# FFN and z of a super-tile one body later, beside its own scan, in a fused Mamba-2 and FFN layer

**Profile.** One profiled execution on the slowest core, in us unless ns is written; L12 is line 12 of the kernel. 1 busy time (PEld: TensorE's weight loads), 2 busy tenths in 40 slices (PEclk: granted clock), 3 DMA queues, 4 the chain that ended last, 5 costly groups with the idle time before them and its releaser, 6 DMA issues.

```text
span 887.5 us, 14490 instructions
## 1 busy us (share of the span) xinstructions
PE 792.7 (89%) x5300; PEld 550.4 (62%) x5369; DVE 611.6 (69%) x975; ACT 535.8 (60%) x1029; POOL 285.1 (32%) x329
## 2 busy tenths in 40 slices
PE   0969979999899989999899989999899988998785
PEld 0458856667566856667566856667566865667333
DVE  6536746886668857886668857886768847776655
ACT  0455277754867467754867467754867467754762
POOL 4351132502442132502442132502442132403432
PEclk9989999999999999999999999999999999999967
DMA  4172200030102120030102120030102110030000
GB/s 152 49 247 47 32 25 1 8 55 26 49 7 37 23 72 1 9 56 27 48 7 38 22 72 1 9 55 26 49 6 36 24 48 1 9 55 26 25 1 24
DMA packets 33526, 33.42 MB, mean 38 GB/s; under 512 B 11312, under 2 KB 28464, under 8 KB 33072
## 3 DMA queue, kind: packets, MB, share of 16 engines
q1 hardware_dynamic: 33456, 32.50, 15.8%
HBM read 23.81 MB, written 8.68 MB: 37 GB/s over the span
## 4 chain that ended last, share of the span: by engine, by line
PE 76%; DVE 7%; ACT 5%; issue 4%; DMA 3%; another core or an unknown queue 1%; POOL 1%; SPq 0%; DVEq 0%; ACTq 0%; POOLq 0%
PE ps L558 33%; PE ps L580 17%; PE ps L618 9%; PE ps L599 4%; PE ps L749 4%; PE ps L757 3%; ACT lm L913 2%; DMA spline_w<-wv 1%; PE ps L626 1%; DVE y L1074 1%; DVE xnt_l L1097 1%; ACT lm L915 1%; PE ps L571 1%; PE ps L518 1%
## 5 line engine op out<-in xcount | busy, mean ns | idle before, releaser
L913 ACT ACTIVATE lm<-ps 128x512 f32<-128x512 f32 x256 | 151.7, 592 | 129.8 <-PE ps L599 83.4
L385 DVE TENSOR_TENSOR lm<-lm,gm 128x512 f32<-128x512 f32 x200 | 145.0, 729 | 103.4 <-ACT lm L915 103.4
L915 ACT ACTIVATE lm<-lm 128x512 f32<-128x512 f32 x256 | 161.8, 632 | 8.0
L618 PE MATMUL ps<-lm,xpad 128*32 128x128 f32 x2048 | 110.6, 291 | 26.3 <-DVE y L1074 16.4
L1086 DVE SCALAR_TENSOR_TENSOR acc<-pre,cw,acc 128x512 f32<-128x512 f32 x144 | 121.6, 845 | 9.6 <-ACT halo L868 9.5
L580 PE MATMUL ps<-wdn,inter 128*128 128x256 f32 x512 | 121.7, 380 | 0.4
L827 ACT ACTIVATE th<-ps 128x512 f32<-128x512 f32 x96 | 57.0, 594 | 94.3 <-PE ps L558 92.9
L558 PE MATMUL ps<-xnt_h,wgu_h 128*128 128x512 f32 x256 | 111.5, 436 | 0.1
L385 POOL TENSOR_TENSOR lm<-lm,gm 128x512 f32<-128x512 f32 x56 | 73.6, 1315 | 116.5 <-ACT lm L915 116.5
L618 PEld LDWEIGHTS ps<-lm,xpad 128*32 128x32 f32 x2048 | 42.4, 109 | 106.1 <-issue 74.3
L580 PEld LDWEIGHTS ps<-wdn,inter 128*128 128x128 f32 x512 | 96.8, 190 | 14.1 <-issue 1.4
(11 more groups left out here) (177 smaller groups left out, 1275.3 us busy)
## 6 DMA issues: line engine op xcount, KB each, us to landing
e_sb<-e_rows SPq DMA_DIRECT2D x64, 128.0 KB, 5.0
xin<-in_hidden_states SPq DMA_DIRECT2D x16, 256.0 KB, 3.9
res<-in_hidden_states SPq DMA_DIRECT2D x16, 256.0 KB, 3.2
out<-res SPq DMA_DIRECT2D x16, 256.0 KB, 2.3
spline_w<-wv SPq DMA_DIRECT2D x3, 1032.0 KB, 8.7
segl<-a_parts SPq DMA_DIRECT2D x96, 8.0 KB
segr<-a_parts SPq DMA_DIRECT2D x96, 8.0 KB
raw_in<-in_in_proj_w SPq DMA_DIRECT2D x1, 1376.0 KB, 6.6
```

Of the source, the lines that this page charges most:

```text
L385: return eng.tensor_tensor(slot, slot, gm[:, k // G, :].unsqueeze(1).broadcast_to([P, 4, P]), ALU.mult)
L618: last = nc.tensor.matmul(py[32 * j:32 * j + 32, (g // 2) * P:(g // 2 + 1) * P], xpad[:, q % 2, head(g, j), :], lm[:, k % 4, j * P:(j + 1) ...
L913: nc.scalar.activation(slot, pseg[k % 2][:], ACT.Relu).then_inc(sm["seg_read"], 1)
L915: nc.scalar.activation(slot, slot, ACT.Exp, scale=-1.0).then_inc(sm["l_ready"], 1)
```

**Old kernel.**

| | before |
|---|---|
| median of 3 runs | 883.98 us (883.48 to 885.02) |
| the profiled execution's own time, and its span | 889.32 us, 887.5 us |
| TensorE busy, mean granted clock | 792.7 us (89% of the span), 0.973 |
| VectorE, ScalarE, GpSimd busy | 611.6, 535.8, 285.1 us |
| TensorE's share of the chain that ended last | 76% |
| DMA | 33.42 MB, mean 38 GB/s |

**Task.**

```python
gate, hBC, dt = split(xn @ in_proj_w.T, [512, 1280])     # z; x, B and C; 32 heads
xs, B, C = split(silu(causal_conv4(hBC)), [512, 640])
dt = clip(softplus(dt + dt_bias), 0, 100);  A = -exp(A_log)
# a scan over the sequence, in chunks: Y_diag = (C B^T * exp(segsum(A dt))) (x dt); states carried; Y_off = C state
y  = rmsnorm((Y_diag + Y_off + D * xs) * silu(gate)) * norm_w
mamba = y @ out_proj_w.T
gate_w, up_w, down_w = [catmull_rom(cp) for cp in (gate_cp, up_cp, down_cp)]     # 1024x256, 1024x256, 256x1024
ffn = (silu(xn @ gate_w.T) * (xn @ up_w.T)) @ down_w.T
```

**Patch.** FFN and z of super-tile s move from body s to body s + 1. So body 0 (`FIRST`) has only the x, B and C projections and the weights, bodies 1 to 7 (`SECOND`, then `MID`) have the projections of s with the FFN and z of s - 1, and body 8 (`LAST`) has FFN and z beside its scan. For that the normalized transposes `xnt_h` and `xnt_l` get two buffers. Bodies of the kind `MID` begin with two z products. The scan's rows come in two halves, each with its own semaphore, so the number of row transfers doubles. The three spline products are made one by one between the x projections, and the third FFN weight is loaded and transposed in body 1. The FFN part of the output is added to the residual in slot 5 of the body after, and the output is stored after that. The row pattern goes from GpSimd to ScalarE, the basis is made in five parts, and the output projection's weight is loaded and scaled in place.

```diff
+FILL = {
+    FIRST: {0: ("T", 0), 1: ("DT", 0), **dict(enumerate([
+        ("SP", 0), ("PAT", 0), ("X", 0), ("X", 1), ("SP", 1), ("X", 2), ("X", 3), ("C", 0), ("SP", 2), ("X", 4), ("C", 1),
+        ("X", 5), ("W", "gate"), ("C", 4), ("C", 5), ("W", "up"), ("C", 2), ("C", 3)], 4))},
+    SECOND: {1: ("T", 0), 3: ("GU", 0), 4: ("DT", 0), 6: ("W", "down"), 7: ("X", 0), 9: ("GU", 1), 10: ("DN", 0), 12: ("X", 1),
+             13: ("GU", 2), 14: ("Z", 0), 15: ("DN", 1), 16: ("X", 2), 18: ("Z", 1), 19: ("X", 3), 21: ("GU", 3),
+             20: ("Z", 2), 22: ("DN", 2), 23: ("X", 4), 25: ("GU", 4), 27: ("X", 5), 28: ("DN", 3), 29: ("Z", 3)},
+    MID: {0: ("Z", 0), 1: ("Z", 1), 2: ("T", 0), 4: ("DT", 0), 5: ("GU", 0), 7: ("X", 0), 9: ("GU", 1), 10: ("DN", 0),
+          12: ("X", 1), 13: ("GU", 2), 15: ("DN", 1), 16: ("X", 2), 18: ("Z", 2), 19: ("X", 3), 21: ("GU", 3),
+          22: ("DN", 2), 23: ("X", 4), 25: ("GU", 4), 27: ("X", 5), 28: ("DN", 3), 29: ("Z", 3)},
+    LAST: {1: ("Z", 0), 3: ("GU", 0), 5: ("Z", 1), 7: ("GU", 1), 9: ("DN", 0), 10: ("Z", 2), 11: ("GU", 2), 13: ("DN", 1),
+           14: ("GU", 3), 16: ("DN", 2), 17: ("Z", 3), 18: ("GU", 4), 20: ("DN", 3), 21: ("GU", 5), 23: ("DN", 4),
+           24: ("GU", 6), 26: ("DN", 5), 27: ("GU", 7), 29: ("DN", 6), 30: ("DN", 7)}}
...
+PE_TAIL = [("YD", 30), ("GU", 5), ("YD", 31), ("DN", 4), ("GU", 6), ("CB", 0), ("BT", 0), ("OUT", 0), ("DN", 5),
+           ("GU", 7), ("OUT", 1), ("DN", 6), ("OUT", 2), ("SS", 0), ("ET", 0), ("DN", 7), ("DD", 0), ("OUT", 3),
+           ("XT", 0)]
...
-        xnt_h, xnt_l = sb("xnt_h", [P, KT, ST], F32R), sb("xnt_l", [P, KT, ST], F32R)
+        xnt_h = [sb(f"xnt_h{b}", [P, KT, ST], F32R) for b in range(2)]
+        xnt_l = [sb(f"xnt_l{b}", [P, KT, ST], F32R) for b in range(2)]
...
+            store_w("gate")
+            load_w("gate")
             load_x(1)
-            spread(0)
...
+            store_w("up")
+            store_parts(0)
+            load_w("up")
+            load_rows(0, 0)
+            store_w("down")
+            load_e(0)
+            load_w("down")
+            load_rows(0, 1)
+            for s in range(1, NST):
+                if s < NST - 1:
+                    load_x(s + 1)
+                store_parts(s)
+                load_rows(s, 0)
+                load_e(s)
+                load_rows(s, 1)
                 store(s - 1)
                 load_res(s)
-            spread(NST - 1)
...
+                if k in (0, HALF * G):
+                    pe.wait_ge(sm["ld_rows1" if k else "ld_rows0"], 16 * N_SEG * (r + 1))
                 if k == 0:
-                    pe.wait_ge(sm["ld_rows"], 16 * N_SEG * (r + 1))
...
+                        if k == RESIDUAL_SLOT and r:
+                            residual(r - 1)
```

More of the change, by code:

```diff
@@ L56, with kind_of @@
[L56 to L61, removed]
+FIRST, SECOND, MID, LAST = "first", "second", "mid", "last"
+def kind_of(s):
+    return {0: FIRST, 1: SECOND, NST: LAST}.get(s, MID)
+FILL = {
[11 more added lines that the diff above has]
+           24: ("GU", 6), 26: ("DN", 5), 27: ("GU", 7), 29: ("DN", 6), 30: ("DN", 7)}}
@@ L62 @@
+SLOTS = {FIRST: max(FILL[FIRST]) + 1, SECOND: NQ * G, MID: NQ * G, LAST: NQ * G}
+NOTHING = (None, 0)
+KINDS = ("gate", "up", "down")
+DT_SLOT = {FIRST: 1, SECOND: 4, MID: 4}
+LOG_SLOT = {FIRST: 5, SECOND: 7, MID: 7}
+SCAN_SLOT = {FIRST: 8, SECOND: 13, MID: 13}
+DECAY_SLOT = {FIRST: 9, SECOND: 15, MID: 15}
+SPLIT_SLOT = 15
+STAT_SLOT = {FIRST: 13, SECOND: 18, MID: 18}
+NORM_SLOT = {FIRST: 17, SECOND: 24, MID: 24}
 RESIDUAL_SLOT = 5
@@ L118, in m_by_dve, with pj_index, pj_bank, pj_total @@
     return sum(i not in POOL_M for i in range(k + 1))
[L121 to L137, removed]
-    by_act = kind in BY_ACT
[L140 to L154, removed]
+def pj_index(s, kind, j):
+    return PJ[kind_of(s)].index((kind, j))
+def pj_bank(s, kind, j):
+    return pj_index(s, kind, j) % PJ_BANKS[kind_of(s)]
+def pj_total(s):
+    return sum(len(PJ[kind_of(i)]) for i in range(s))
+def pj_freed(order, by_act):
+    return sum((k in BY_ACT) == by_act for k, _ in order)
+def pj_freed_total(s, by_act):
+    return sum(pj_freed(PJ[kind_of(i)], by_act) for i in range(s))
+def pj_count(s, kind, j):
+    by_act = kind in BY_ACT
+    return pj_freed_total(s, by_act) + pj_freed(PJ[kind_of(s)][:pj_index(s, kind, j) + 1], by_act)
+def pj_made(s, kind, j):
+    return pj_total(s) + pj_index(s, kind, j) + 1
+def tanh_index(s, kind, j):
+    return TANH[kind_of(s)].index((kind, j))
+def tanh_made(s, kind, j):
+    orders = [[t for t in TANH[kind_of(i)] if t[0] != "C"] for i in range(s + 1)]
+    return sum(len(o) for o in orders[:s]) + orders[s].index((kind, j)) + 1
+def u_made(s, j):
+    return CB * s + [i for kind, i in TANH[kind_of(s)] if kind == "C"].index(j) + 1
 def cols(q):
@@ L302, in mamba_ffn_kernel @@
             pcoef = sb("pcoef", [P, 3, 2, 4, RPP], c=early)
-            pcoef_t = sb("pcoef_t", [P, 3, P], c=early)
-            wv = [sb(f"wv{i}", [P, RPP, SEG], c=early) for i in range(3)]
-        segl = sb("segl", [P, 4, 2, ST], BF16)
+            wv = {i: sb(f"wv{i}", [P, RPP, SEG], c=early) for i in (1, 2, 0)}
         lm = sb("lm", [P, XB, 4 * P])
-        y = sb("y", [P, XB, ST])
         tt = sb("tt", [P, 2, NQ, HEADS])
@@ L326, in mamba_ffn_kernel, with w_bank @@
                  "up": raw_in[:, :, :].rearrange("p a b -> p (a b)")[:, 0:NSAMP // P],
-                 "down": wv[0][:, :, :].rearrange("p a b -> p (a b)")[:, 0:NSAMP // P]}
-        KINDS = ("gate", "up", "down")
+                 "down": gz[:, :, :].rearrange("p a b -> p (a b)")}
         W_BANKS = (6, 7, 0, 1)
+        def w_bank(n):
+            return psum[n % 2 if n >= W_FIRST["down"] else W_BANKS[n % len(W_BANKS)]]
         def weight_parts(kind, parts, ps):
@@ L422, in _ @@
                     sp.wait_ge(sm["in_low"], 1)
+                elif kind == "down":
+                    sp.wait_ge(sm["w_trans"], W_FIRST["up"])
                 wide = FFN if kind == "down" else HID
@@ L497, in _ @@
                              stop=True).then_inc(sm["place_psum"], 1)
[L499 to L508, removed]
-                    for n in range(SPLINE_UNITS):
-                        m = SPLINE_UNITS * i + n
-                        if m >= len(W_BANKS):
-                            i0, n0 = divmod(m - len(W_BANKS), SPLINE_UNITS)
-                            if n0 == SPLINE_UNITS - 1:
-                                pe.wait_ge(sm["spline_dve"], i0 + 1)
-                            else:
-                                pe.wait_ge(sm["spline_act"], (SPLINE_UNITS - 1) * i0 + n0 + 1)
-                        rows, c0, c1 = spline_unit(n)
-                        nc.tensor.matmul(psum[W_BANKS[m % len(W_BANKS)]][:, 0:c1 - c0], pcoef_t[rows, i, :],
-                                         basis[rows, c0:c1], start=True, stop=True).then_inc(sm["spline_psum"], 1)
@@ new lines, in spline @@
+            def spline(i):
+                if i == 0:
+                    pe.wait_ge(sm["poly_ready"], 1)
+                    for t in range(3):
+                        last = nc.tensor.transpose(psum[W_BANKS[0]][:, t * P:(t + 1) * P],
+                                                   pcoef[:, t, :, :, :].rearrange("p a b c -> p (a b c)"), ident[:])
+                    last.then_inc(sm["poly_t"], 1)
+                    pe.wait_ge(sm["poly_t_ready"], 1)
+                for n in range(SPLINE_UNITS):
+                    m = SPLINE_UNITS * i + n
+                    if i == 0:
+                        pe.wait_ge(sm["basis_ready"], min(n + 1, BASIS_PARTS - 1) if n < SPLINE_UNITS - 1 else BASIS_PARTS)
+                    if m >= len(W_BANKS):
+                        i0, n0 = divmod(m - len(W_BANKS), SPLINE_UNITS)
+                        if n0 == SPLINE_UNITS - 1:
+                            pe.wait_ge(sm["spline_dve"], i0 + 1)
+                        else:
+                            pe.wait_ge(sm["spline_act"], (SPLINE_UNITS - 1) * i0 + n0 + 1)
+                    rows, c0, c1 = spline_unit(n)
+                    nc.tensor.matmul(psum[W_BANKS[m % len(W_BANKS)]][:, 0:c1 - c0], pcoef_t[rows, i, :],
+                                     basis[rows, c0:c1], start=True, stop=True).then_inc(sm["spline_psum"], 1)
@@ L530, in weights @@
                         continue
-                    nb = len(W_BANKS)
-                    if n >= nb:
-                        whole = W_GROUPS[n - nb][0] == "down"
-                        pe.wait_ge(sm["w_high" if whole else "w_low"], n - nb + 1)
+                    first = W_FIRST["down"]
+                    if n >= first + 2:
+                        pe.wait_ge(sm["w_high"], n - 1)
+                    elif n >= first:
+                        pe.wait_ge(sm["w_low"], first)
+                    elif n >= len(W_BANKS):
+                        pe.wait_ge(sm["w_low"], n - len(W_BANKS) + 1)
@@ L552, in project, with pj_free @@
```

(170 more changed lines are left out.)

351 lines of the change are left out of this document (158 added, 193 removed), and 4 rows, old and new, of the table FILL_ALONE.

**Effect.** The edit cost 7.0% of the run time.

| | before | after |
|---|---|---|
| median of 4 runs | 884.47 us | 947.65 us (942.59 to 948.48) |
| the profiled execution's span | 887.5 us | 946.6 us |
| TensorE busy, mean granted clock | 792.7 us, 0.973 | 811.7 us, 0.961 |
| TensorE's share of the chain that ended last | 76% | 54% |
| VectorE's and ScalarE's shares of it | 7%, 5% | 20%, 13% |

The kernel is slower: the ratio is 1.0696, with a 95% interval of 1.0665 to 1.0726.

The account below looks back on a forecast made before the run. The prediction took TensorE to bound the seven bodies with projections and a scan, and the chain of weights the first body after the change. Its sum was 884 - 55 - 14 + 25 = 840 us, range 825 to 858.

Parts of the forecast that it names:

- Seven bodies: Bodies with projections and a scan: work stays, 2.5 us saved in each, 17 us, less 3 us in the second.
- The two z products at the opening: Opening wait of a body, up to the dt product: two z projections, 2.8 us, fill it; 2.5 us counted per body.
- First body: Before the first scan: FFN and z leave, the weight chain bounds it, scan starts at 62 us; 55 us gained.
- Last body: End of the kernel: 42 us more TensorE work, some 17 us absorbed by idle time, 70 becomes 95 us; 25 us lost.
- The way to the other side: Doubled row transfers on a single queue feed each scan 8 us late, first scan at 85 us: about 890 us; slower 0.04.

**Why the prediction was wrong.**

The forecast was 840 us, 44 us faster; it is 947.65 us, 63 us slower.

- **The main cause is the new order of slots.** A body (the program's pass over one super-tile) with a scan has 32 slots, one for each step of it. Two things in the order cost time. Three x projections stand two slots behind a gate/up pair (two projections of the FFN), and the PSUM bank that they need isn't free yet; TensorE, in order, then stands, and behind the longest of these waits (2.0 us) its matmuls start 0.43 us apart instead of 0.23, at half the clock. And the Ln of the time steps (a logarithm on ScalarE, with two changes of function table) shares the slot of one of these x projections, so that the scan's exponentials come late. With the three x projections moved one slot on and the Ln with them, and all else of the change kept, the kernel took 905.1 us, 42.6 of the 63 us less, and a middle body 102.3 us instead of 108.6. So it is neither the halved rows, nor the second transposes buffer, nor z beside its own scan that made most of the loss.

- **The two shares.** The Ln moved one slot alone gave back 18.8 us (928.9 us); the x projections moved in addition gave 21.2 us more (907.7 us). The two look like shares of about the same size that add up. It is not shown that they are independent, since no run moved the x projections and left the Ln where it was. Nor is sharing a slot enough for the loss: one slot on, the Ln and the x projection still share one, and the kernel took the 905.1 us. That the distance alone can cost as much is shown by the kernel before: with three x projections moved to two slots behind their pairs, two of them in exchange with a down product, and its Ln untouched, it took 928.8 us (one run) instead of 883.8.

- **Seven bodies, forecast 14 us shorter: 72.5 us longer.** This is the step that failed. The forecast said that a body's work stays and that its time is that work plus the wait at its opening. The work did stay (5,303 matmul records against 5,300), and from the last exponent argument of a body to the first of the next it is 27.9 us, 1.8 less than before. But from its first argument to its last a body grew from 70.4 to 81.2 us. Before, every gate/up pair but the last had three slots to the next projection; the new table gives three pairs of a body only two. In a middle body of 109.1 us TensorE stands for 11.7 us, where it stood for 5.6 before; the waits for the gate's product went from 1.8 to 3.7 us and those for VectorE to take the scan's sum out of PSUM, the longest of them behind the late exponentials, from 1.5 to 2.9 us. Its busy time, for the same matmuls, went from 94.6 to 97.4 us, at a granted clock of 0.97 instead of 0.98. The forecast added durations and never asked of each projection who frees its bank, and when, nor what stands ahead of the exponentials on ScalarE.

- **The two z products at the opening** were to hide its wait. They fill banks too: the transposes behind them wait for VectorE's z product, 2.3 us a body, where the dt product waited 1.1 us before.

- **First body, forecast 55 us shorter: 45.9 us.** Right in kind, with one term too small. The forecast had the up weight back from memory at about 54 us and the first exponent argument some 8 us later, at 62. The weight came as forecast, at about 54.4 us (issued at 49.0, landed 5.4 us later), but the first argument came 16.8 us after that, at 71.23. VectorE is what the chain goes through: it splits the gate and up weights, four products of 0.6 us each time, in one order with the convolutions and silus that now stand at the same place. TensorE's transposes of the up weight wait for it (TensorE's timeline of the kernel after):

```profile
59.44 3.30 PE L582 MATMUL ps<-ident,raw_in 128*128 128x128 f32 x16 [3.44 <-DVE wgu_l L1124]
```

The chain of waits of the kernel after:

```profile
58.72 2.37 DVE wgu_l L1124 x4
...
65.04 2.39 DVE wgu_l L1124 x4
...
67.75 1.20 DVE u L1210 x2
```

- **Last body, forecast 25 us longer: 32.6 us.** Right in kind as well; the overlap was too large. Of 42 us of added matmuls the idle time of TensorE was to take in some 17. TensorE's busy time in this body rose by 35.1 us (47.8 to 82.9), with the clock at 1.00 up to the tail where it had been 0.72 to 0.86 in most of the slots before, and its idle time fell by 2.5 us only (22.5 to 20.0). Waits of the same sort stand in it, 2.3 us for a gate product and 4.0 us for z products.

- **The way to the other side** was named as row transfers through one queue that feed the scan late, which was given a chance of 0.04. In no body with a scan do TensorE's waits of the kernel after name a transfer. The side was right to name and its mechanism wrong; it was the only mechanism looked at.

With the three x projections and the Ln one slot on, the kernel still loses 21 us (905.1 against 883.8). In the profiled executions it is 16.6 us (spans of 904.1 against 887.5; the one of the kernel before was 5 us above its median): 46.5 us won in the first body, 32.5 lost in the last, 16.4 in the second and 14.2 in the six middle ones. Spreading the second body's opening as well took 3 us of the median (902.0 us). What the middle bodies still lose, and whether some order of slots makes the move pay, is open.

The Trainium skill, in Perfetto Trace Analysis, section Optimizing Tensor Performance (Matmuls), says that independent groups of matmuls should rotate through PSUM banks so that the evacuation of one overlaps the matmuls of the next. The trace agrees, and shows what limits it with two banks and evacuating engines that work in their own order: in a middle body the three projections two slots behind a pair waited 2.0, 0.3 and 1.3 us, and of those three slots behind none did. Three slots are no safe distance by themselves: in the kernel before one such place in a body waited 1.8 us, and with the x projections moved one waits 0.8 us.

**What to carry to other kernels.**

When work is moved between places of an ordered schedule, sum the durations, and then walk the buffers: for each producer, which buffer it takes, which engine frees it, and what stands ahead of that freeing in the engine's own order. Three x projections moved by one slot were worth 6 us a body in the kernel before, with no instruction added. When a schedule has several suspects, move one and hold the others still: the run that moved the x projections and the Ln together gained 42.6 us, and it took the runs with the Ln held in one slot to see that nearly half of it may be the Ln's.

**What the runs showed of the hardware.**

- In the kernel after, a wait of 2.00 us on TensorE was followed by matmuls that started 0.43 us apart instead of 0.23, at a granted clock of 0.53, so by an estimate from these it cost about 1.2 us more over the six matmuls behind it. A wait of 1.34 us later in the same body was not: 0.23 us apart, clock 1.00.
- Bodies of one kernel, with the same work, differ by their granted clock. With the x projections and the Ln one slot on, two middle bodies in a row, with the same waits on TensorE within 0.1 us, took 103.7 and 100.9 us; the difference lies in their first eight slots, 21.1 us at a clock of 0.84 and 18.2 us at 1.00, and TensorE stood for 3.4 us of these in both.
- Each change of ScalarE's function table took 1.28 us, and the next operation started 0.02 us after it; an Ln between two exponentials took two of them. The Trainium skill, in ScalarE: Activation LUTs, section What ACT_TABLE_LOAD costs, states about 1,283 ns for the load, which the trace bears out; the drain of about the same length that it adds shows nowhere in these rows.
